# Attention kernel: values product one place earlier in the loop, and longer idle products in the opening

## The diff under test

Three lists and one helper change. In the loop V of the next pair moves from behind S3 to ahead of it, and M4, M5 stand among S3 to S6 at other places; on VectorE Vs moves ahead of u1, and o1 behind R4. In the opening an idle product gets 512 columns instead of 256, and three more (I6, I7, I8) stand between M8 and M11.

```diff
-PE_PLAN = ("T Q+ K+ X0 X1 W G11- M0+ M1+ S0 S1 S2 M2+ D1- M3+ S3 V+ S4 S5 M4+ S6 M5+ Y1- M6+ M7+ S7 D0 G3 "
+PE_PLAN = ("T Q+ K+ X0 X1 W G11- M0+ M1+ S0 S1 S2 M2+ D1- M3+ V+ S3 S4 M4+ S5 S6 M5+ Y1- M6+ M7+ S7 D0 G3 "
            "M8+ S8 S9 S10 M9+ Y0 M10+ M11+ S11 G7")
...
-DVE_PLAN = ("Tc Z Qlo+ Klo+ R0+ R1+ X0 X1 W R2+ R3+ t1- u1- Vs+ o1- R4+ R5+ Ya1- R6+ R7+ t0 u0 R8+ o0 q "
+DVE_PLAN = ("Tc Z Qlo+ Klo+ R0+ R1+ X0 X1 W R2+ R3+ t1- Vs+ u1- R4+ o1- R5+ Ya1- R6+ R7+ t0 u0 R8+ o0 q "
             "R9+ R10+ Ya0 R11+ Rc+")
...
-PE_FIRST = ("Q+ K+ M0+ M1+ M2+ I0+ M3+ I1+ M4+ I2+ M5+ I3+ M6+ I4+ M7+ I5+ M8+ M9+ M10+ M11+ Q++ T+ "
+PE_FIRST = ("Q+ K+ M0+ M1+ M2+ I0+ M3+ I1+ M4+ I2+ M5+ I3+ M6+ I4+ M7+ I5+ M8+ I6+ M9+ I7+ M10+ I8+ M11+ Q++ T+ "
             "K++ S0+ S1+ S2+ V+")
...
-            def idle_products(n):
-
-                t_.matmul(pv[:, 0:n], ident[:, :], causal[:, 0:n], start=True, stop=True)
+            def idle_products():
+
+                t_.matmul(pv[:, :], ident[:, :], causal[:, :], start=True, stop=True)
 
             pe.wait_ge(consts_done, NCONST)
             for n in range(NIDLE):
-                idle_products(HALF)
+                idle_products()
...
                 elif name[0] == "I":
-                    idle_products(2 * P)
+                    idle_products()
```

## The computation

```python
xn = layernorm(x)                          # x: 4 x 1024 x 128
q, k, v = heads(xn @ Wq), heads(xn @ Wk), heads(xn @ Wv)      # 16 heads of 64
w = softmax(q @ k.T / 64 + causal)
mask = clip((key_index + span_val * 1024) / 33, 0, 1)         # per head and key
w = w * mask;  w = w / (sum(w) + 1e-8)
attn = (w @ v) @ Wo
ffn = (clip(round(xn / scale), -127, 127) * scale) @ (ternary - 1).T + bias
out = x + attn + ffn
```

## The kernel as it stood

| | |
|---|---|
| time, median of 3 | 1004.36 us (1003.91 to 1006.89) |
| the profiled execution | 1003.91 us, span 1002.2 us |
| TensorE products (PE) | 981.3 us busy, 98% |
| TensorE weight loads (PEld) | 631.0 us, 63% |
| VectorE (DVE) | 768.3 us, 77% |
| GpSimd (POOL) | 708.8 us, 71% |
| ScalarE (ACT) | 451.3 us, 45% |
| granted TensorE clock, 0 to 20 us | 1.00 |
| 20 to 30 us | 0.88 |
| 30 to 40 us | 0.95 |
| every stretch from 40 us on | 1.00 |

### One profiled run, no edit

How to read it: one execution, slowest core, us unless ns; L and a number is a source line. 1 busy time by engine, 2 the same in 40 slices (tenths; PEclk the granted TensorE clock), 3 DMA queues, 4 the chain that set the end, 5 groups by cost and what they waited for, 6 DMA issues and landing times.

```text
span 1002.2 us, 19150 instructions
## 1 busy us (share of the span) xinstructions
PE 981.3 (98%) x7081; PEld 631.0 (63%) x7081; DVE 768.3 (77%) x1734; ACT 451.3 (45%) x607; POOL 708.8 (71%) x650
## 2 busy tenths in 40 slices
PE   7799999999999999999999999999999999999997
PEld 3566666666665666666666666666666666666654
DVE  8778888878788888877767877777877777787752
ACT  4344454444454444454444454444454443454442
POOL 8666767667767668767767777667767667767673
PEclk9999999999999999999999999999999999999999
DMA  6000000000000000000000000000000000000000
GB/s 176 3 3 2 2 1 3 2 2 3 1 23 2 3 2 3 1 3 2 3 12 12 2 3 2 2 3 2 2 2 24 2 3 2 1 2 2 2 1 22
DMA packets 16117, 8.52 MB, mean 9 GB/s; under 512 B 5388, under 2 KB 15628, under 8 KB 16024
## 3 DMA queue, kind: packets, MB, share of 16 engines
q1 hardware_dynamic: 15416, 7.16, 2.7%
q10 hardware_dynamic: 608, 0.14, 0.1%
HBM read 4.33 MB, written 2.10 MB: 6 GB/s over the span
## 4 chain that ended last, share of the span: by engine, by line
PE 88%; DVE 8%; issue 2%; DMA 1%; ACT 1%; SPq 0%; DVEq 0%; ACTq 0%
PE ring L939 25%; PE pv L956 25%; PE ring L912 12%; PE beside L995 7%; PE beside L968 6%; PE ring L885 3%; PE ring L881 3%; PE ring L882 3%; DVE ring L732 2%; DVE v L718 2%; PE ring L899 1%; DVE beside L756 1%; PE beside L983 1%; PE beside L919 1%; PE ring L900 1%
## 5 line engine op out<-in xcount | busy, mean ns | idle before, releaser
L541 ACT ACTIVATE prob<-ring 128x1024 f32<-128x1024 f32 (+3 forms) x384 | 293.6, 810 | 348.2 <-PE ring L939 348.2
L475 POOL TENSOR_TENSOR psumd<-psumd,prob 128x512 f32<-128x512 f32 (+1 forms) x252 | 410.7, 1630 | 28.7 <-ACT prob L541 0.8
L732 DVE CUSTOM_DVE_ANT_0 ring<-ring,causal 128x128 f32<-128x128 f32 (+3 forms) x512 | 240.3, 517 | 96.4 <-PE ring L912 96.0
L939 PE MATMUL ring<-q,k 64*128 64x512 f32 (+3 forms) x2304 | 280.0, 347 | 3.9 <-DMA mrow<-maxrow 2.4
L956 PE MATMUL pv<-prob,v 128*64 128x512 f32 (+3 forms) x1536 | 267.2, 490 | 0.0
L448 POOL TENSOR_SCALAR_AFFINE_SELECT prob<-prob 128x256 f32<-128x256 f32 x256 | 107.0, 419 | 218.0 <-ACT prob L541 215.8
L939 PEld LDWEIGHTS ring<-q,k 64*128 64x128 f32 x2304 | 195.2, 185 | 39.4 <-DVE rowmax L732 5.7
L956 PEld LDWEIGHTS pv<-prob,v 128*64 128x64 f32 x1536 | 104.7, 137 | 153.6 <-issue 139.9
L736 DVE TENSOR_REDUCE rowmax<-ring 128x2 f32<-128x1024 f32 x128 | 151.4, 1222 | 4.7 <-PE ring L912 1.4
L471 POOL TENSOR_TENSOR psumd<-prob 128x768 f32<-128x768 f32 x64 | 134.8, 2106 | 23.1 <-ACT prob L541 18.3
L912 PE MATMUL ring<-k,q 64*128 64x512 f32 (+3 forms) x768 | 143.2, 408 | 5.4 <-ACT k L530 1.2
(11 more groups left out here) (112 smaller groups left out, 942.4 us busy)
## 6 DMA issues: line engine op xcount, KB each, us to landing
x_sb<-in_L_attn_query SPq DMA_DIRECT2D x4, 512.0 KB, 5.2
kext<-kext SPq DMA_DIRECT2D x128, 4.0 KB, 1.7
out<-x_sb SPq DMA_DIRECT2D x8, 256.0 KB, 2.5
mrow<-maxrow SPq DMA_DIRECT2D x64, 4.0 KB
xn_sb<-in_L_attn_Wv SPq DMA_DIRECT2D x1, 512.0 KB, 5.2
wo<-in_L_attn_Wo SPq DMA_DIRECT2D x1, 512.0 KB, 7.3
xn_sb<-in_L_attn_Wq SPq DMA_DIRECT2D x1, 448.0 KB, 3.5
xn_sb<-in_L_attn_Wk SPq DMA_DIRECT2D x1, 448.0 KB, 4.2
```

The lines of the kernel that those rows point to most:

```text
L475: g.tensor_tensor(acc[:, :, lo:HALF], acc[:, :, lo:HALF], pr[:, :, lo:HALF], ALU.add).then_inc(acc_done, 1)
L541: a.activation(prob[n % NPROB][:, :, lo:HALF], ring[:, slot(f"S{t}", i), :, lo:HALF], ACT.Exp, scale=1.0 / DH).then_inc(exp_done, 1)
L732: last = v.tensor_tensor_reduce(out=ring[:, s, h, 0:n], in0=ring[:, s, h, 0:n], in1=causal[:, HALF - n:HALF], scale=1.0, scalar=MASKED, op ...
L939: last = t_.matmul(ring[:, s, h, lo:HALF], k[p][rows, keys], q[p][rows, cols], start=(at == 0), stop=(at == len(parts) - 1))
```

## Measured

Run time went up by 1.2%.

The changed kernel took 1015.88 us (median of 4 executions, 1014.71 to 1017.94) against 1004.55 us (1003.91 to 1006.89) for the kernel before: ratio 1.0116, 95% interval 1.0094 to 1.0139. Fifteen later executions of it took 1013.90 to 1021.15 us, with mean granted clocks of 1.00 down to 0.990. The profiled execution took 1013.19 us, with a span of 1011.5 us and a mean granted clock of 1.00, against 1003.91 us, 1002.2 us and 0.997.

A forecast was written before the change was run, and what follows sets the result against it. The prediction took TensorE to set the pace, busy 981.3 of 1002.2 us. It summed 1004.4 + 10 (loop) + 3 (opening) = 1017 and forecast 1016 us, range 1006 to 1022.

The forecast's parts named there:

- The slots and the sign: In the loop, M4 takes V's slot and comes right behind S4, still waiting for Vs; slower at chance 0.78.
- The forecast loop term: In the loop: M4 loses about 0.33 us more per pair, +10 us with 30 pairs.
- the whole loss is M4's wait for Vs: In the loop: M4 starts near 589.0 instead of 588.49, a loss of 0.5 us where it was 0.18.
- The step on Y1: Output Y1 in the loop: it now waits for o1 behind R4 and has o1 just in time; no cost counted.
- The opening: +3: Before the first T: longer and added idle products give 7.5 us more TensorE work, counted as +3 us.
- absorb more than half: In the opening: VectorE, the slower engine there, absorbs more than half of the 7.5 us of added TensorE work.
- A steadier clock gives nothing back: In the opening: no gain from the clock, since T waited for VectorE and not for the products.
- The sum: Whole kernel: 1004.4 + 10 + 3 = 1017 us, with 1016 us predicted.

## Afterwards

### Why the prediction was right in its sum, and which of its steps were not

**The main cause of the measured time** is the loop: in TensorE's new order the maxima product M4 waits longer for Vs (VectorE's weighting of the values), and the output projection Y1 has to wait for o1 (VectorE's normalised values), which stands at the end of the row R3, t1, Vs, u1, R4, o1. The interval from one T (transposed maxima, once per pair) to the next grew by 0.266 us, 7.98 us over 30 pairs: in each pair M5 came 0.18 later behind D1, the denominators of the pair before, and Y1 another 0.11. With the loop's lists alone changed the kernel was 1.0085 times as slow (1.0061 to 1.0109), and 7.5 us slower at an equal granted clock.

**The slots and the sign were right.** The prediction said that V ahead of S3 makes M4 the unit behind S4, so that M4 meets the end of Vs sooner, and that putting Vs ahead of u1 gives only part of that back. Both halves were shown: with TensorE's new order and VectorE's old one the 30 intervals add up to 929.32 us, with VectorE's new one to 909.96, before to 901.98. So 27.3 us are lost by the one and 19.4 regained by the other. The forecast loop term was +10 for 30 pairs, measured +7.98.

**The step that failed is that the whole loss is M4's wait for Vs, 0.33 more per pair.** From the starts of M4 with its wait and with the wait gone or nearly gone (VectorE's step t1 left out and u1 made a plain negation), the wait was 0.21 before (5.61 against 5.40 us behind D1) and 0.34 after (4.88 against 4.54): 0.13 more, not 0.33. The forecast had Vs begin where u1 did, at 3.73 behind D1, and M4 able to start at 4.48. Measured, Vs began at 3.61, since it started 0.09 before t1's end while u1, which takes t1's result, had started 0.03 after it; M4 could start only at 4.54; and the old wait was 0.21, not 0.18.

The wait is passed on by another way than the forecast's as well. R4 started 0.15 after M4's end and o1 stands behind R4, so M4's wait reaches Y1 through VectorE's row, where an estimated 0.19 us is R4's wait for M4 (it started 0.11 after u1's end, and 0.08 before the end of the step ahead of it where M4 came early). Taking the wait away by moving Vs ahead of t1 brought M4 to 4.54, but the 30 intervals still took 912.61 us, 2.65 more than in the changed kernel: Vs then started only 0.04 behind V's last product, u1 0.03 behind t1's end, and o1 ended 0.11 later; S6 waited for ScalarE's exponential of S4 and M5 for R4.

**The step on Y1 failed: it does not get o1 just in time.** Before, Y1 started 0.33 after M5 (7.21 and 6.88 behind D1) and a microsecond after o1; in the changed kernel, 0.44 after M5 and 0.15 after o1. That is 0.11 of the 0.27 per pair. The prediction put this term at nothing and gave no row for it; it was worth some 3 us in all. M4 standing one unit earlier is also a reason to have R4, 1.22 us long, ahead of o1, since M5 now takes M4's slot and needs R4; no run tried o1 ahead of R4 with Vs early.

**What TensorE's own order costs is small, and not wholly separated.** With M3 directly ahead of V the weight loads of V stand idle by 0.25 us (7.1 us in 29 pairs), a line that the kernel before doesn't have, and S4 began 0.10 later behind D1 (medians 3.56 and 3.46). The Trainium skill, "TensorEngine Tiling (Array Packing)", Key Properties, says that a change of the tiling mode drains TensorE. M3 uses 64 rows and V 128, so the idle time agrees with it, but the kernel before has the same change from S3 to V with only 0.07 us between the loads, and no run isolates it. Of M5's 0.18, M4's longer wait takes 0.13, which leaves 0.05 for the order. With the step t1 left out of VectorE's list and u1 made a negation in both kernels M5 was 0.03 apart (6.86 and 6.83), though S6 then waited for ScalarE; the two kernels were 4.31 us apart over the 30 intervals. That distance overstates the order, as the negation took 1.14 us in the one and 0.74 in the other.

**The opening: +3 was about right at an equal clock, its reasoning was half right.** The first T came 1.65 us later in the profiled executions, which had different clocks (1.00 up to 50 us in the changed kernel; 0.88 and 0.95 between 20 and 40 us before). With the opening alone changed, the executions at a granted clock of 0.998 were 2.9 us slower, those at 0.997 3.1, the one at 0.994 4.6, and the medians 1.5. VectorE did absorb more than half, but then had to wait for TensorE: in the changed kernel it stood idle about 0.26 us for each of several maxima products, so TensorE had become the slower engine there. An idle product of 512 columns took 1.06 us from start to start of its neighbours (20.08 to 21.14) and not the 1.30 taken from the first ones, and one of 256 columns 0.63: 5.8 us more TensorE work instead of 7.5. "A steadier clock gives nothing back" is not borne out by the medians, though the gain is an estimate (1.5 us in place of 3, with the ratio's interval from 0.9996 to 1.0026): in the profile of the kernel before, TensorE had 0.88 from 20 to 30 us and 0.95 from 30 to 40, with VectorE waited for anyway. But over many executions the clocks differ: the lowest of 25 executions of the kernel before had 0.987 and their median 0.994, while with the opening alone changed all ten had 0.994 or more and seven of them 0.997 or 0.998. The changed kernel, with the same opening, went down to 0.990 (1021.15 us) in one of 20, so a longer idle product doesn't keep the clock up in every execution.

Another part of the late work in the opening was hidden by chance, as the row maxima step Rc (L743) and GpSimd's addition show, first in the kernel before:

```profile
29.48 2.35 POOL L438 TENSOR_TENSOR x_sb<-x_sb,bias_b 128x1024 f32<-128x1024 f32 x1
29.94 1.91 DVE L743 TENSOR_TENSOR rowmax<-rowmax,rowmax 128x8 f32<-128x8 f32 x1
```

and after the change:

```profile
33.33 0.17 DVE L743 TENSOR_TENSOR rowmax<-rowmax,rowmax 128x8 f32<-128x8 f32 x1
```

Rc on eight columns took 1.91 us and ended at 31.85, 0.02 after GpSimd's addition; 3.4 us later it had no such neighbour and took 0.17. The Trainium skill, "SBUF — State Buffer", section "SBUF: two separate sides", states that a VectorE instruction with two SBUF inputs and a GpSimd instruction that reads SBUF take a shared port pair by an exclusive lock for a whole instruction; both traces agree with that. With the loop alone changed Rc again ended 0.02 after the same addition, and took 1.07 us. So VectorE ran 3.4 us later at this point and T only 1.65.

**The sum.** Terms forecast: +10 for the loop and +3 for the opening. Measured: +7.98, -0.37 in the first pair and +1.65 in the profiled execution, 9.3 us of span; 11.3 us between the medians, with executions of the changed kernel at clocks of 0.994 to 0.998 beside the profiled one at 1.00. The time, 1015.88, lay close to the forecast partly by luck: M4's longer wait and Y1's new one, which the forecast put at nothing, added up to nearly what the first alone had been given (0.266 per pair in all, forecast 0.33).

### What to carry to other kernels

In a ring of slots, moving a unit one place moves the reader that its slot's next user waits for, and the place of every later slot too: write down for each moved unit which read it now waits for, and see whether a short unit has taken the place of a long one between them. When an engine's row of steps runs almost without a gap and two units of another engine wait in it, moving one step forward can shift the wait instead of ending it; compare the end of the whole row with the last unit that needs it. Look at the small gaps too: steps that wait for nothing started 0.08 us before the end of the one ahead, so a gap of 0.11 was 0.19 us of waiting. Measure such a loop by the interval between two marks of it, which here agreed to 0.1 us in 900 while the times of single executions spread over 5 us and more.

### What the runs showed of the hardware

The negation of a 128x512 float32 tile, SBUF to SBUF, took 1.13 us on VectorE while GpSimd was adding, more than the 0.68 us of the two-input step that it replaced, when it stood for u1 in the changed kernel with t1 left out. In the kernel before with the same two changes, where it stood beside another instruction of GpSimd, it took 0.74 us, and in the last pair, with GpSimd idle, 0.43. Rc was held up in the loop too: from the second pair on, before and after the change, it ended 0.02 to 0.03 us after a GpSimd addition and took about 0.66 us, against 0.17 alone. The granted clock in the opening differed between executions of the same kernel (the mean of the whole span 0.987 to 0.998), and the time went with it: 1009.68 us at 0.987, 1004.38 us at 0.998. In the traces of this case the lower clock lay in the first 60 us; in the kernel before with t1 left out and u1 made a negation, the clock of three of these stretches was:

```profile
20.00:30.00 10.00, 9.86 (x27) 4.31 (x26) 7.86 (x19) 4.32 (x4) 9.62 (x6) 0.54 0.36 88
30.00:40.00 10.00, 8.50 (x44) 6.46 (x45) 7.17 (x19) 3.77 (x5) 3.16 (x4) 0.78 0.03 5
40.00:50.00 10.00, 8.33 (x55) 6.47 (x54) 6.05 (x18) 1.84 (x5) 5.78 (x7) 0.83 0.00 1
```

The columns are the stretch, its length, busy time and instructions of the five engines, then the granted clock (0.54, 0.78, 0.83), the DMA share and GB/s.
